# Two couples of pair sums per quad added up on GpSimd ahead of the denominator matmuls

## The chip, the cores and the metric

The kernel runs on 8 cores of one Trainium2 chip. Each core has one batch entry and a quarter of its 1,024 tokens, 256 rows, and all cores run the same program on their own rows, with no exchange between them. The metric is the device time of the slowest core in microseconds.

## The reference

A block of four parts on x (2 x 1024 x 512, float32) with a context ctx of 2 x 2048 x 512: a one-head cross attention, a low-rank mixture of experts with a gate, a 16-head cross attention with a mask over the context, and a low-rank feed-forward part. The change lies in the third part:

```python
q = _split_heads(query @ Wq + bq)          # 16 heads of 32
k = _split_heads(key @ Wk + bk)            # key = value = ctx, 2048 rows
v = _split_heads(value @ Wv + bv)
logits = jnp.einsum('bhqd,bhkd->bhqk', q, k) * scale + mask * NEG
attn = jax.nn.softmax(logits, axis=-1)
out = jnp.einsum('bhqk,bhkd->bhqd', attn, v)
```

The softmax's denominator, the sum of exp(logit - shift) over the 2,048 context rows for each head and query row, is what the change adds up in another way.

## The kernel before

The program has three stages: the first attention, the experts and the projections of keys and values (`first_stage`), the 16-head attention (`second_stage`, about 200 to 310 us), and the output projection with the feed-forward part (`third_stage`). Each engine runs its own list of instructions in the order in which it is written and waits on semaphores; nothing reorders them.

In `second_stage` the 16 heads go in 4 quads (u = 0 to 3) of 4 heads. A quad has 16 steps g, one for each 128 context rows. Step g is: TensorE computes the scores of 4 heads against 128 context rows (`second(g)`, line 1296), ScalarE takes the exponential of 128 x 1024 of them into one of four buffers (line 1159, the profile calls them exps), and TensorE multiplies them with the values (`values(g)`, line 1308), adding up in the PSUM bank BOTH. Two steps make a period p, so that a quad has 8 periods (QP) and the kernel 32.

The denominators: for pair j (the two steps of period j), GpSimd adds the two exponential tiles into `pair_sum[j % 2]` (line 1137), and TensorE multiplies that with a matrix of ones (`sum_pair(j)`, line 1315), adding up over the quad beside the values in BOTH. That is for quads 0 to 2, pairs 0 to 23 (POOL_PAIRS). In the last quad VectorE makes the pair sums (line 1199) and also adds them two and two (line 1203), and TensorE takes one sum in two periods.

TensorE's order in a period p: `second(2p)`, some tiles of the first pass of the next quad, `second(2p+1)`, more such tiles, `visit(p-1)` and again tiles. A tile of the first pass (line 1102) is 128 x 512 scores whose maxima VectorE takes (line 1238); the three banks for them are reused in turn, so each tile waits for the reduction of the tile three before. In quads 0 to 2 most periods have 5 tiles, the last two and the first one of a quad 2 or 3. `visit(p)` is `values(2p)`, `values(2p+1)` and `sum_pair(p)`. So visit j comes one period after the pair's exponentials are made, and the next pair's exponentials end at about the time of visit j.

GpSimd's list: for each j wait for the exponentials of steps 2j and 2j+1, wait until `pair_sum[j % 2]` has been used (`pair_used(j - 2)`), add; and at the third pair of a quad, after its add, also the scaling of the quad before (line 1143). ScalarE's exponential g waits for pair (g - 4) // 2, as it overwrites that buffer. VectorE takes the reciprocals of a finished quad's denominators in four chunks in the second period of the next quad (line 1213), between the reductions.

Of the kernel before, what the change touches and what calls it, by code (L numbers as in the profile page):

```python
# [11 lines left out]
ALU = mybir.AluOpType  # L12
# [21 lines left out]
QUADS = H // HPQ  # L34
# [123 lines left out]
def cols(c):  # L158
    return slice(c * P, (c + 1) * P)
# [836 lines left out]
PERIODS, QP = STEPS // 2, KT // 2  # L996
CHUNKS = 4
MOVE_AT, INVERT_AT, SCALE_AT, BIAS_AT = 0, 1, 2, 3
LAST_SUMS = [(j, j + 1) for j in range(PERIODS - QP, PERIODS, 2)]
LAST_PAIR = PERIODS - 1  # L1000
POOL_PAIRS = PERIODS - QP
LED = 3
QUAD1_SLOTS = {p: (2, 2, 1) for p in range(6)}
LATER_SLOTS = {-2: (0, 1, 1), -1: (1, 1, 1), 0: (1, 1, 1), 1: (1, 2, 1), 2: (2, 2, 1), 3: (2, 2, 1), 4: (2, 2, 1),
# [4 lines left out]
def first_pass_order():  # L1009
# [5 lines left out]
    for u in range(1, QUADS):  # L1015
# [4 lines left out]
        if u == 1:  # L1020
            before, tiles = tiles[:LED], tiles[LED:]
        assert len(places) >= len(tiles)
# [3 lines left out]
    return before, beside  # L1026


def second_stage(nc, d, s, sh, m, sem):

    ps = sh.ps
    FIRST, SECOND, BOTH, LAST_SUM = (0, 1, 4), (2, 5), 7, 4
    k_aug, q_aug, v_sb, probs, pair_sum, o_all = m.k_aug, m.q_aug, m.v_sb, m.exps, m.pair_sum, m.o_all
# [7 lines left out]
    shift_step, shift_moved = sem("shift_step"), sem("shift_moved")  # L1041
    second_done, exp_done, values_done = sem("second_done"), sem("exp_done"), sem("values_done")
    pair_added, pair_by_dve, group_added = sem("pair_added"), sem("pair_by_dve"), sem("group_added")
    sums_done, both_moved, inverted = sem("sums_done"), sem("both_moved"), sem("inverted")
    o_scaled, o_biased, last_step = sem("o_scaled"), sem("o_biased"), sem("last_step")
    sh.first_read, sh.exp_done, sh.last_step, sh.o_biased = first_read, exp_done, last_step, o_biased
# [7 lines left out]
    def pair_ready(j):  # L1054

        return (pair_added, j + 1) if j < POOL_PAIRS else (pair_by_dve, j - POOL_PAIRS + 1)

    def pair_used(j):


        if j < POOL_PAIRS:
            return sums_done, j + 1
        i, second_of_two = divmod(j - POOL_PAIRS, 2)
        return (sums_done, POOL_PAIRS + i + 1) if second_of_two else (group_added, i + 1)

    def load_head(sp, head):

# [63 lines left out]
    def gpsimd(pool):  # L1131
        for j in range(POOL_PAIRS + SCALE_AT + 1):
            if j < POOL_PAIRS:
                pool.wait_ge(exp_done, 2 * j + 2)
                if j >= 2:
                    pool.wait_ge(*pair_used(j - 2))
                nc.gpsimd.tensor_tensor(pair_sum[j % 2][:, :, :], probs[2 * j % P_SLOTS][:, :, :],  # L1137
                                        probs[(2 * j + 1) % P_SLOTS][:, :, :], ALU.add).then_inc(pair_added, 1)
            if j % QP == SCALE_AT and j >= QP:
                u = j // QP - 1  # L1140
                pool.wait_ge(inverted, CHUNKS * (u + 1))
                pool.wait_ge(both_moved, u + 1)
                nc.gpsimd.tensor_tensor(o_all[:, u, :], both[:, 0:OWN], inverse[:, :], ALU.mult).then_inc(o_scaled, 1)

    def scalar(act):
        def move_both(u):
            act.wait_ge(values_done, (u + 1) * KT)
            act.wait_ge(sums_done, (u + 1) * QP)
            if u > 0:
                act.wait_ge(o_scaled, u)  # L1150
            nc.scalar.activation(both[:, :], ps[:, BOTH, :], ACT.Copy).then_inc(both_moved, 1)

        for g in range(STEPS):
            act.wait_ge(second_done, g + 1)
            if g >= P_SLOTS:
                act.wait_ge(values_done, g - P_SLOTS + 1)
                act.wait_ge(*pair_ready((g - P_SLOTS) // 2))
            at = SECOND[g % 2]
            nc.scalar.activation(probs[g % P_SLOTS][:, :, :].rearrange("p (a b) q -> p a (b q)", a=2),  # L1159
                                 ps[:, at:at + 2, :], ACT.Exp).then_inc(exp_done, 1)  # L1160
            if g % 2 == 1 and g >= KT:
                u, at = g // KT - 1, g % KT // 2
                if at == MOVE_AT:
                    move_both(u)
                elif at == BIAS_AT:
                    act.wait_ge(o_scaled, u + 1)
                    nc.scalar.activation(o_all[:, u, :], o_all[:, u, :], ACT.Identity, bias=m.bv1[:, u:u + 1]
                                         ).then_inc(o_biased, 1)

    def vector(dve):  # L1170
# [24 lines left out]
        def add_pairs(j):  # L1195

            dve.wait_ge(exp_done, 2 * j + 2)
            dve.wait_ge(*pair_used(j - 2))
            v.tensor_tensor(pair_sum[j % 2][:, :, :], probs[2 * j % P_SLOTS][:, :, :],
                            probs[(2 * j + 1) % P_SLOTS][:, :, :], ALU.add).then_inc(pair_by_dve, 1)  # L1200
            if j % 2 == 1:
                dve.wait_ge(*pair_ready(j))
                v.tensor_tensor(pair_sum[j % 2][:, :, :], pair_sum[(j - 1) % 2][:, :, :], pair_sum[j % 2][:, :, :], ALU.add
                                ).then_inc(group_added, 1)
# [10 lines left out]
        def divide_last():  # L1215

            u = QUADS - 1
            dve.wait_ge(sums_done, POOL_PAIRS + len(LAST_SUMS))
            dve.wait_ge(o_scaled, u)
            for t in range(QT):  # L1220
                v.reciprocal(inverse[:, cols(t)], ps[:, LAST_SUM, cols(t)]).then_inc(last_step, 1)
                dve.wait_ge(values_done, STEPS)
                dve.wait_ge(last_step, 3 * t + 1)
                v.tensor_tensor(o_all[:, u, cols(t)], ps[:, BOTH, cols(t)], inverse[:, cols(t)], ALU.mult
                                ).then_inc(last_step, 1)
                dve.wait_ge(last_step, 3 * t + 2)
                v.tensor_scalar(o_all[:, u, cols(t)], o_all[:, u, cols(t)], m.bv1[:, u:u + 1], None, ALU.add
                                ).then_inc(last_step, 1)
# [19 lines left out]
        for p in range(PERIODS):  # L1248
# [8 lines left out]
            if POOL_PAIRS <= p < LAST_PAIR:  # L1257
                add_pairs(p)
        divide_last()

    def tensor(pe):
# [38 lines left out]
        def values(g):  # L1300
            u, kt = divmod(g, KT)
            if kt == 0:
                pe.wait_ge(sh.act_done, ACT_AT[("v", NCH - 1, CT - 1)])
                if u > 0:
                    pe.wait_ge(both_moved, u)
            pe.wait_ge(exp_done, g + 1)
            for h in range(HPQ):
                last = mm(ps[h * HD:(h + 1) * HD, BOTH, 0:OWN], v_sb[kt // CT][:, kt % CT, (u * HPQ + h) * HD:(u * HPQ + h + 1) * HD],  # L1308
                          probs[g % P_SLOTS][:, h, :], start=(kt == 0), stop=(kt == KT - 1), skip_group_check=True)
            last.then_inc(values_done, 1)  # L1310

        def add_up(exps, bank, at, begin, end):

            for h in range(HPQ):
                last = mm(ps[h * HD:(h + 1) * HD, bank, at:at + OWN], ones[:, 0:HD], exps[:, h, :], start=begin, stop=end,  # L1315
                          skip_group_check=True)
            return last

        def sum_pair(j):

            pe.wait_ge(*pair_ready(j))
            add_up(pair_sum[j % 2], BOTH, OWN, False, j % QP == QP - 1).then_inc(sums_done, 1)

        def sum_last(i):

            j = LAST_SUMS[i][-1]
            pe.wait_ge(group_added, i + 1)
            add_up(pair_sum[j % 2], LAST_SUM, 0, i == 0, False).then_inc(sums_done, 1)

        def visit(p):  # L1330

            values(2 * p)
            values(2 * p + 1)
            if p < POOL_PAIRS:
                sum_pair(p)
            elif p > POOL_PAIRS + 1 and p % 2 == 0:
                sum_last((p - POOL_PAIRS) // 2 - 1)

# [13 lines left out]
        for p in range(PERIODS):  # L1352
            second(2 * p)
            for x in beside[p][0]:
                first(x)
            second(2 * p + 1)
            for x in beside[p][1]:
                first(x)
            if p > 0:
                visit(p - 1)  # L1360
            for x in beside[p][2]:
                first(x)
        last_visit()

    return sync, gpsimd, scalar, vector, tensor


# [169 lines left out]
def build(nc, d, out):  # L1537
# [4 lines left out]
    with ExitStack() as ctx:  # L1542
# [7 lines left out]
        sh.act_done, sh.dve_done, sh.pool_done = sem("act_done"), sem("dve_done"), sem("pool_done")  # L1550
        sh.const_ready, sh.w_loaded = sem("const_ready"), sem("w_loaded")
        second = second_stage(nc, d, s, sh, m, sem)
        stages = [first_stage(nc, d, s, sh, m, sem), second, third_stage(nc, d, out, sh, m, sem)]
        block = ctx.enter_context(nc.Block())
# [67 lines left out]
```

## Time and profile before

| | us |
|---|---|
| time, median of 3 runs (343.11, 343.18, 358.58) | 343.18 |
| the profiled execution's own time | 343.34 |
| its span on the slowest core, core 3 | 341.6 |
| spans of the 8 cores | 340.4 to 341.6 |
| TensorE busy (matmul) | 326.1, 95% |
| VectorE busy | 222.7, 65% |
| ScalarE busy | 149.3, 44% |
| GpSimd busy | 116.8, 34% |

In the profile PE is TensorE's matmuls, PEld its weight loads, DVE VectorE, ACT ScalarE and POOL GpSimd. A float32 matmul with 32 columns of weights shows as two records, so the 4 matmuls of a `sum_pair` are 8 records. The granted TensorE clock was 0.998 to 1.000 of full speed on all cores.

### The profile page before, as it was taken

To read this page: it belongs to the slowest core of one execution; us is meant where nothing else is said; L and a number is where in the kernel's file an instruction comes from. 1 tells how busy PE (TensorE), PEld (TensorE's weight loads), DVE (VectorE), ACT (ScalarE), POOL (GpSimd) and SP (SyncE) were. 2 spreads that over 40 slices of the span, in tenths; PEclk is the share of its full clock that TensorE was granted. 3 is DMA by queue.
4 is the path that set the end of the run, shared out by engine and by line. 5 is a ranking of instruction groups with operands and counts; after the bars stand their busy time and mean duration, and the time that the engine had idled before them with its cause. 6 is when DMAs were issued, how large, how long until landed. Compare 5 with 4: busy or idle time off the path is not lost.

```text
span 341.6 us, 6286 instructions; the slowest of 8 cores (340.4 to 341.6 us)
## 1 busy us (share of the span) xinstructions
PE 326.1 (95%) x2373; PEld 256.1 (75%) x2373; DVE 222.7 (65%) x380; ACT 149.3 (44%) x234; POOL 116.8 (34%) x97
## 2 busy tenths in 40 slices
PE   2999999999998999999999999999999999999896
PEld 2888989898898988677888766666666666664795
DVE  5393843788739672634648898888887983885411
ACT  1383414404936361051321134465556565982463
POOL 6030300100792252570300007667657757200400
PEclk9999999999999999999999999999999999999999
DMA  7998998698999089850746118109506960000001
GB/s 166 305 310 295 123 229 260 158 170 206 132 279 244 31 175 223 196 113 0 160 103 146 50 54 187 38 15 231 128 2 149 319 183 0 2 2 0 4 16 48
DMA packets 24046, 46.56 MB, mean 136 GB/s; under 512 B 4778, under 2 KB 7850, under 8 KB 22332
## 3 DMA queue, kind: packets, MB, share of 16 engines
q1 hardware_dynamic: 23724, 46.14, 56.3%
q8 instruction: 20, 0.33, 0.5%
q14 instruction: 10, 0.08, 0.1%
q10 hardware_dynamic: 292, 0.01, 0.1%
HBM read 34.03 MB, written 8.93 MB: 126 GB/s over the span
## 4 chain that ended last, share of the span: by engine, by line
PE 76%; DMA 8%; DVE 7%; ACT 3%; issue 2%; POOL 2%; SPq 1%; DVEq 0%; ACTq 0%; POOLq 0%
PE ps L165 15%; PE ps L917 12%; PE ps L1102 9%; PE ps L1308 8%; PE ps L1296 8%; PE ps L877 7%; PE ps L951 5%; DMA scratch_k<-k_part 5%; PE ps L1315 3%; DMA w_k<-in_wk 3%; DVE part_max L1238 3%; PE ps L1509 2%; PE ps L1503 2%; PE ps L1473 2%; DVE inverse L1213 1%
## 5 line engine op out<-in xcount | busy, mean ns | idle before, releaser
L1159 ACT ACTIVATE exps<-ps 128x1024 f32<-128x1024 f32 x64 | 62.6, 1025 | 40.4 <-PE ps L1296 40.4
L1137 POOL TENSOR_TENSOR pair_sum<-exps,exps 128x1024 f32<-128x1024 f32 x24 | 57.2, 2384 | 65.4 <-ACT exps L1159 65.4
L1238 DVE TENSOR_REDUCE part_max<-ps 128x1 f32<-128x512 f32 x96 | 61.3, 681 | 12.6 <-PE ps L1102 12.2
L1102 PE MATMUL ps<-k_aug,q_aug 114*128 114x512 f32 x128 | 48.3, 430 | 1.8 <-DVE part_max L1238 0.9
L917 PE MATMUL ps<-w_kv,ctxT 128*128 128x512 f32 x192 | 48.5, 396 | 0.0
L165 PE MATMUL ps<-ctxT,w_kv 128*128 128x512 f32 x192 | 45.0, 392 | 0.0
L917 PEld LDWEIGHTS ps<-w_kv,ctxT 128*128 128x128 f32 x192 | 35.8, 188 | 8.5 <-issue 0.5
L1296 PEld LDWEIGHTS ps<-q_aug,k_aug 114*128 114x128 f32 x256 | 36.9, 188 | 6.8 <-issue 2.5
L165 PEld LDWEIGHTS ps<-ctxT,w_kv 128*128 128x128 f32 x192 | 35.6, 188 | 7.3
L1296 PE MATMUL ps<-q_aug,k_aug 114*128 114x256 f32 x256 | 40.2, 286 | 0.0
L1102 PEld LDWEIGHTS ps<-k_aug,q_aug 114*128 114x128 f32 x128 | 23.0, 188 | 16.1 <-DVE part_max L1238 12.0
L1308 PE MATMUL ps<-exps,v_sb 128*32 128x256 f32 x512 | 34.4, 385 | 0.0
L588 ACT ACTIVATE v_sb<-ps 128x512 f32<-128x512 f32 x16 | 9.6, 599 | 48.0 <-PE ps L917 48.0
L585 ACT ACTIVATE k_part<-ps,bk 128x512 fp32r<-128x512 f32 x16 | 10.9, 689 | 32.1 <-PE ps L165 19.2
L165 PE MATMUL ps<-folded,ctxT 128*128 128x258 f32 x192 | 23.9, 283 | 0.2 <-DVE k_part L737 0.2
L165 PEld LDWEIGHTS ps<-folded,ctxT 128*128 128x128 f32 x192 | 23.5, 189 | 0.7 <-DVE k_part L737 0.4
L737 DVE SCALAR_TENSOR_TENSOR k_part<-ps,bk,k_part 128x512 fp32r<-128x512 f32 x16 | 11.8, 740 | 18.7 <-ACT k_part L585 12.3
L785 DVE TENSOR_REDUCE early_max<-ps 128x1 f32<-128x1024 f32 x16 | 19.5, 1224 | 5.2 <-PE ps L1102 5.2
L1308 PEld LDWEIGHTS ps<-exps,v_sb 128*32 128x32 f32 x512 | 13.5, 109 | 12.4 <-issue 4.9
L951 PE MATMUL ps<-exps_high,ctx_high 128*128 128x258 f32 x64 | 18.3, 286 | 1.1 <-DVE ctx_low L758 1.1
L951 PE MATMUL ps<-exps_high,ctx_low 128*128 128x258 f32 x64 | 18.1, 282 | 0.0
L951 PE MATMUL ps<-exps_low,ctx_high 128*128 128x258 f32 x64 | 18.0, 282 | 0.0
(199 smaller groups left out, 491.5 us busy)
## 6 DMA issues: line engine op xcount, KB each, us to landing
k_aug<-scratch_k SPq DMA_DIRECT2D x48, 256.0 KB
scratch_k<-k_part SPq DMA_DIRECT2D x32, 256.0 KB, 8.7
stage<-in_ctxT SPq DMA_DIRECT2D x4, 1024.0 KB, 18.6
stage<-in_ctx SPq DMA_DIRECT2D x4, 1024.0 KB, 11.5
q_aug<-q_part SPq DMA_DIRECT2D x48, 32.0 KB, 1.9
k_aug<-rows SPq DMA_DIRECT2D x10, 128.0 KB
w_q_v<-in_wq0T SPq DMA_DIRECT2D x4, 256.0 KB, 6.7
w_k<-in_wk SPq DMA_DIRECT2D x1, 1024.0 KB, 11.3
```

Source lines behind the costliest of these rows:

```text
L165: last = nc.tensor.matmul(out, w, x, start=(k == 0), stop=(k == len(pairs) - 1))
L737: v.scalar_tensor_tensor(out=k_part[1][slot % K_SLOTS][:, :], in0=ps[:, bank(step), :], scalar=bk1[:, step[2]:step[2] + 1], in1=k_part[0][ ...
L785: v.tensor_reduce(m.early_max[:, i // 2, i % 2:i % 2 + 1], ps[:, at:at + 2, :].rearrange("p n k -> p (n k)"), AX_X, ALU.max).then_inc(dve_ ...
L877: last = mm(out, w, x, start=(k == 0), stop=(k == len(pairs) - 1))
L917: last = mm(out, w, x, start=(j == 0), stop=(j == len(pairs) - 1))
L951: last = mm(ps[:, c, 0:NT], rows[a][:, k, cols(c)], exps[b][:, k, :], start=(n + k + i == 0), stop=(n == NCH - 1 and k == CT - 1 and i == ...
L1102: return nc.tensor.matmul(out, q_aug[u][:, h, cols(t)], k_aug[(u * HPQ + h) % HEAD_SLOTS][:, n * 512:(n + 1) * 512], start=True, stop=True)
L1137: nc.gpsimd.tensor_tensor(pair_sum[j % 2][:, :, :], probs[2 * j % P_SLOTS][:, :, :], probs[(2 * j + 1) % P_SLOTS][:, :, :], ALU.add).then_ ...
L1159: nc.scalar.activation(probs[g % P_SLOTS][:, :, :].rearrange("p (a b) q -> p a (b q)", a=2), ps[:, at:at + 2, :], ACT.Exp).then_inc(exp_do ...
L1238: v.tensor_reduce(part_max[:, h * QT + t, n:n + 1], ps[:, bank, :], AX_X, ALU.max).then_inc(first_read, 1)
L1296: last = mm(ps[:, SECOND[g % 2] + h // 2, h % 2 * OWN:(h % 2 + 1) * OWN], k_aug[(u * HPQ + h) % HEAD_SLOTS][:, cols(kt)], q_aug[u][:, h, : ...
L1308: last = mm(ps[h * HD:(h + 1) * HD, BOTH, 0:OWN], v_sb[kt // CT][:, kt % CT, (u * HPQ + h) * HD:(u * HPQ + h + 1) * HD], probs[g % P_SLOTS ...
```

## The change

GpSimd adds the pair sum of period 8u to that of period 8u+1 and the one of 8u+4 to that of 8u+5, in quads 0 to 2 (POOL_GROUPS). The added tile replaces the second pair's. TensorE then takes one sum for each such couple, in the visit after the second pair's (8u+2 and 8u+6), ahead of that visit's own pair. Visits 8u, 8u+1, 8u+4 and 8u+5 hold no sum, 8u+2 and 8u+6 hold two, 8u+3 and 8u+7 hold one as before. The last quad is not changed. The rest of the diff is the counting of the semaphores.

```diff
--- before.py
+++ after.py
@@ -999,6 +999,7 @@
 LAST_SUMS = [(j, j + 1) for j in range(PERIODS - QP, PERIODS, 2)]
 LAST_PAIR = PERIODS - 1
 POOL_PAIRS = PERIODS - QP
+POOL_GROUPS = (0, 4)
 LED = 3
 QUAD1_SLOTS = {p: (2, 2, 1) for p in range(6)}
 LATER_SLOTS = {-2: (0, 1, 1), -1: (1, 1, 1), 0: (1, 1, 1), 1: (1, 2, 1), 2: (2, 2, 1), 3: (2, 2, 1), 4: (2, 2, 1),
@@ -1026,6 +1027,28 @@
     return before, beside
 
 
+def group_of(j):
+
+
+
+    return next((j % QP - at + 1 for at in POOL_GROUPS if 0 <= j % QP - at < 2), 0)
+
+
+def groups_before(j):
+    return sum(group_of(i) == 2 for i in range(j))
+
+
+def sums_in_visit(p):
+
+
+    due = [p - 1] if p > 0 and group_of(p - 1) == 2 else []
+    return due + ([p] if group_of(p) == 0 else [])
+
+
+SUMS = [j for p in range(POOL_PAIRS) for j in sums_in_visit(p)]
+QUAD_SUMS = len(SUMS) // (QUADS - 1)
+
+
 def second_stage(nc, d, s, sh, m, sem):
 
     ps = sh.ps
@@ -1041,6 +1064,7 @@
     shift_step, shift_moved = sem("shift_step"), sem("shift_moved")
     second_done, exp_done, values_done = sem("second_done"), sem("exp_done"), sem("values_done")
     pair_added, pair_by_dve, group_added = sem("pair_added"), sem("pair_by_dve"), sem("group_added")
+    pool_group_added = sem("pool_group_added")
     sums_done, both_moved, inverted = sem("sums_done"), sem("both_moved"), sem("inverted")
     o_scaled, o_biased, last_step = sem("o_scaled"), sem("o_biased"), sem("last_step")
     sh.first_read, sh.exp_done, sh.last_step, sh.o_biased = first_read, exp_done, last_step, o_biased
@@ -1059,9 +1083,9 @@
 
 
         if j < POOL_PAIRS:
-            return sums_done, j + 1
+            return (pool_group_added, groups_before(j) + 1) if group_of(j) == 1 else (sums_done, SUMS.index(j) + 1)
         i, second_of_two = divmod(j - POOL_PAIRS, 2)
-        return (sums_done, POOL_PAIRS + i + 1) if second_of_two else (group_added, i + 1)
+        return (sums_done, len(SUMS) + i + 1) if second_of_two else (group_added, i + 1)
 
     def load_head(sp, head):
 
@@ -1136,6 +1160,10 @@
                     pool.wait_ge(*pair_used(j - 2))
                 nc.gpsimd.tensor_tensor(pair_sum[j % 2][:, :, :], probs[2 * j % P_SLOTS][:, :, :],
                                         probs[(2 * j + 1) % P_SLOTS][:, :, :], ALU.add).then_inc(pair_added, 1)
+                if group_of(j) == 2:
+                    pool.wait_ge(pair_added, j + 1)
+                    nc.gpsimd.tensor_tensor(pair_sum[j % 2][:, :, :], pair_sum[(j - 1) % 2][:, :, :],
+                                            pair_sum[j % 2][:, :, :], ALU.add).then_inc(pool_group_added, 1)
             if j % QP == SCALE_AT and j >= QP:
                 u = j // QP - 1
                 pool.wait_ge(inverted, CHUNKS * (u + 1))
@@ -1145,7 +1173,7 @@
     def scalar(act):
         def move_both(u):
             act.wait_ge(values_done, (u + 1) * KT)
-            act.wait_ge(sums_done, (u + 1) * QP)
+            act.wait_ge(sums_done, (u + 1) * QUAD_SUMS)
             if u > 0:
                 act.wait_ge(o_scaled, u)
             nc.scalar.activation(both[:, :], ps[:, BOTH, :], ACT.Copy).then_inc(both_moved, 1)
@@ -1215,7 +1243,7 @@
         def divide_last():
 
             u = QUADS - 1
-            dve.wait_ge(sums_done, POOL_PAIRS + len(LAST_SUMS))
+            dve.wait_ge(sums_done, len(SUMS) + len(LAST_SUMS))
             dve.wait_ge(o_scaled, u)
             for t in range(QT):
                 v.reciprocal(inverse[:, cols(t)], ps[:, LAST_SUM, cols(t)]).then_inc(last_step, 1)
@@ -1318,7 +1346,10 @@
 
         def sum_pair(j):
 
-            pe.wait_ge(*pair_ready(j))
+            if group_of(j) == 2:
+                pe.wait_ge(pool_group_added, groups_before(j) + 1)
+            else:
+                pe.wait_ge(*pair_ready(j))
             add_up(pair_sum[j % 2], BOTH, OWN, False, j % QP == QP - 1).then_inc(sums_done, 1)
 
         def sum_last(i):
@@ -1332,7 +1363,8 @@
             values(2 * p)
             values(2 * p + 1)
             if p < POOL_PAIRS:
-                sum_pair(p)
+                for j in sums_in_visit(p):
+                    sum_pair(j)
             elif p > POOL_PAIRS + 1 and p % 2 == 0:
                 sum_last((p - POOL_PAIRS) // 2 - 1)
 
```

## Rows read from the trace of the kernel before

**Rows 1.** The page, part 1: busy us, share of the span, instructions

```profile
PE 326.1 (95%) x2373; PEld 256.1 (75%) x2373; DVE 222.7 (65%) x380; ACT 149.3 (44%) x234; POOL 116.8 (34%) x97
```

**Rows 2.** Busy time by stretch, quads 0 and 1; us then instructions per engine

```profile
core 3: us, PE busy (x) PEld busy (x) DVE busy (x) ACT busy (x) POOL busy (x), PEclk, DMA share, GB/s
205.00:233.80 28.80, 28.80 (x289) 18.97 (x289) 24.61 (x39) 15.94 (x17) 19.07 (x8) 1.00 0.44 97
233.80:263.00 29.20, 28.75 (x297) 18.95 (x289) 23.97 (x41) 16.63 (x18) 19.78 (x9) 1.00 0.49 110
```

**Rows 3.** Groups by line, 185 to 300 us: busy, mean ns, idle before, releaser

```profile
L1137 POOL TENSOR_TENSOR pair_sum<-exps,exps 128x1024 f32<-128x1024 f32 x24 | 57.2, 2384 | 65.4 <-ACT exps L1159 65.4
```

**Rows 4.** Timeline, last quad, weight loads: start us, us, engine, line, [idle before]

```profile
296.96 0.59 PEld L1308 LDWEIGHTS ps<-exps,v_sb 128*32 128x32 f32 x16
...
297.64 0.35 PEld L1315 LDWEIGHTS ps<-pair_sum,ones 128*32 128x32 f32 x8
...
298.40 1.00 PEld L1296 LDWEIGHTS ps<-q_aug,k_aug 114*128 114x128 f32 x8 [0.41 <-issue]
...
299.54 0.59 PEld L1308 LDWEIGHTS ps<-exps,v_sb 128*32 128x32 f32 x16
...
300.54 1.17 PEld L1296 LDWEIGHTS ps<-q_aug,k_aug 114*128 114x128 f32 x8 [0.41 <-ACT exps L1159]
```

**Rows 5.** Timeline, end of quad 2, pair 22 and visit 22

```profile
285.81 2.39 POOL L1137 TENSOR_TENSOR pair_sum<-exps,exps 128x1024 f32<-128x1024 f32 x1 [1.44 <-ACT exps L1159]
...
286.83 0.59 PEld L1308 LDWEIGHTS ps<-exps,v_sb 128*32 128x32 f32 x16
...
288.25 0.64 PE L1315 MATMUL ps<-pair_sum,ones 128*32 128x256 f32 x8 [0.34 <-POOL pair_sum L1137]
...
288.82 1.00 PEld L1296 LDWEIGHTS ps<-q_aug,k_aug 114*128 114x128 f32 x8 [0.41 <-issue]
```

**Rows 6.** Timeline, quad 0: pairs 1 and 5, visits 2 and 6

```profile
208.30 2.38 POOL L1137 TENSOR_TENSOR pair_sum<-exps,exps 128x1024 f32<-128x1024 f32 x1 [0.61 <-ACT exps L1159]
...
215.49 0.59 PEld L1308 LDWEIGHTS ps<-exps,v_sb 128*32 128x32 f32 x16 [0.24 <-issue]
...
223.80 2.38 POOL L1137 TENSOR_TENSOR pair_sum<-exps,exps 128x1024 f32<-128x1024 f32 x1 [1.45 <-ACT exps L1159]
...
229.35 0.59 PEld L1308 LDWEIGHTS ps<-exps,v_sb 128*32 128x32 f32 x16 [0.25 <-issue]
...
230.24 0.61 PE L1315 MATMUL ps<-pair_sum,ones 128*32 128x256 f32 x8
```

**Rows 7.** Timeline, quad 1: pairs 9 and 13, visits 10 and 14

```profile
237.08 2.39 POOL L1137 TENSOR_TENSOR pair_sum<-exps,exps 128x1024 f32<-128x1024 f32 x1 [0.87 <-ACT exps L1159]
...
244.44 0.59 PEld L1308 LDWEIGHTS ps<-exps,v_sb 128*32 128x32 f32 x16 [0.25 <-issue]
...
252.80 2.38 POOL L1137 TENSOR_TENSOR pair_sum<-exps,exps 128x1024 f32<-128x1024 f32 x1 [1.46 <-ACT exps L1159]
...
258.59 0.59 PEld L1308 LDWEIGHTS ps<-exps,v_sb 128*32 128x32 f32 x16 [0.25 <-issue]
```

**Rows 8.** Timeline, quad 2: pairs 17 and 21, visit 18

```profile
266.30 2.40 POOL L1137 TENSOR_TENSOR pair_sum<-exps,exps 128x1024 f32<-128x1024 f32 x1 [0.87 <-ACT exps L1159]
...
273.66 0.59 PEld L1308 LDWEIGHTS ps<-exps,v_sb 128*32 128x32 f32 x16 [0.25 <-issue]
...
281.99 2.39 POOL L1137 TENSOR_TENSOR pair_sum<-exps,exps 128x1024 f32<-128x1024 f32 x1 [1.45 <-ACT exps L1159]
```

**Rows 9.** Timeline, quad 1, period 9: VectorE's reductions and TensorE's wait

```profile
239.48 2.42 DVE L1238 TENSOR_REDUCE part_max<-ps 128x1 f32<-128x512 f32 x4
...
240.16 0.19 PEld L1102 LDWEIGHTS ps<-k_aug,q_aug 114*128 114x128 f32 x1 [0.78 <-DVE part_max L1238]
```

**Rows 10.** Lines 1143 and 1203, each by itself: ns min/median/max, first and last start

```profile
L1143 POOL TENSOR_TENSOR o_all<-bo,inverse x3: 737/740/1592, 242.9 to 294.6; 128x256 f32<-128x256 f32 x3
...
L1203 DVE TENSOR_TENSOR pair_sum<-pair_sum,pair_sum x3: 1225/1225/1641, 295.6 to 304.7; 128x1024 f32<-128x1024 f32 x3
```

## The prediction

> **What bounds the kernel now.** I read the page's busy shares first. TensorE is busy for 95% of the span and GpSimd for 34% [rows 1]. That average says little about this change, which lives in the 16-head attention alone, so next come the stretches of quads 0 and 1. There TensorE is busy for 28.80 of 28.80 us and 28.75 of 29.20, and GpSimd for 19.07 and 19.78 us, two thirds [rows 2]. So in these quads TensorE's list sets the pace. The groups by line then tell what GpSimd does: 24 pair adds of 2.384 us, each after an idle time that the exponentials end [rows 3]. GpSimd is never behind on average. What counts is one add at a time, so the rest is read from the timeline: when a pair add starts, when the visit that uses it comes, and how much lies between.
>
> The timeline has one place where the two meet already. At the end of quad 2 the pair add of period 22 runs from 285.81 to 288.20, and TensorE, whose visit began at 286.83, starts its sum only at 288.25 [rows 5]. GpSimd's add is on the path there, and a handoff costs 0.05 us.
>
> **What the change takes from TensorE.** In the last quad visits with and without a sum stand side by side. With one it is 298.40 - 296.96 = 1.44 us from the first value load to the next score load, without one 300.54 - 299.54 = 1.00 us [rows 4]. A sum costs TensorE 0.44 us. Each couple takes two sums out (its two own visits) and puts one into the visit after. For six couples that is 6 x 0.44 = 2.64 us net if TensorE sets the pace at every one.
>
> At two of them it does not. In the second period of quads 1 and 2 VectorE takes four reciprocals between its reductions. In quad 1 its last four reductions run on to 241.90 (239.48 + 2.42), and TensorE's next tile waits 0.78 us for a reduction at 240.16 [rows 9]. A visit 8 (or 16) that ends 0.44 us sooner only lengthens that wait, which is the longer of the two. So couples 8/9 and 16/17 gain 0.44 at visit 9 (17) and pay it back at visit 10 (18): nothing. The other four gain 0.44 each: **-1.76 us**.
>
> **What it adds on GpSimd.** Six adds of 128x1024 from two tiles of SBUF, the output over one of the inputs. The trace has no such add on GpSimd. The nearest row is the pair add of the same size, type and number of inputs, 2.39 us [rows 3, 5], and I take that: on VectorE the same add in place (line 1203) has a median of 1.225 us [rows 10], so the form has no odd price there. Bounds: from below VectorE's 1.23 us for it; from above GpSimd's 128x256 scaling at 0.74 us, four times over, 2.96 us [rows 10].
>
> The Trainium skill speaks against such a move: GPSIMD Engine Reference, section 4.1 Engine selection, puts two-input elementwise work at about twice VectorE's time on GpSimd. The trace agrees, with 2.39 against 1.23 us. By that rule the add would be 2 x 1.23 = 2.46 us, and the sum below some 0.2 us higher.
>
> **Where it lies on the path.** GpSimd's list is in order, so behind the couple's add stands the next pair's add, and behind that the visit with two sums. The chain from the start t of the couple's second pair add: pair add, wait for its own semaphore, couple's add, next pair add, handoff to TensorE. That is 3 x 2.39 + 3 x 0.05 = t + 7.32 us, provided that the next pair's exponentials are there by then (the couple's add ends 4.88 us after t, and the pairs start some 3.6 us apart: 28.8 us over 8 [rows 2], 285.81 - 281.99 = 3.82 at the last couple [rows 5, 8]). In the visit TensorE wants the first sum 0.89 us after its value loads begin (230.24 - 229.35) [rows 6], the second 0.44 later, at 1.33. The visit itself comes 0.88 us earlier than before, since two sums are gone ahead of it. (At 10 and 18 it is 0.44, as above.) In times of the trace of before, each couple by itself:
>
> - couple 0/1: ready at 208.30 + 7.32 = 215.62, wanted at 215.49 - 0.88 + 1.33 = 215.94 [rows 6]. Hidden, 0.32 us to spare.
> - 4/5: ready at 223.80 + 7.32 = 231.12, wanted at 229.35 - 0.88 + 1.33 = 229.80 [rows 6]. TensorE waits **1.32 us**. The periods here have 2 or 3 first-pass tiles where the earlier ones have 5, so the visits come closer together.
> - 8/9: ready at 237.08 + 7.32 = 244.40, wanted at 244.44 - 0.44 + 1.33 = 245.33 [rows 7]. Hidden, 0.93 to spare. The scaling behind it adds 0.74 us [rows 10] and ends at 245.1; the next pair's sum is wanted a period later.
> - 12/13: ready at 252.80 + 7.32 = 260.12, wanted at 258.59 - 0.88 + 1.33 = 259.04 [rows 7]. It waits **1.08 us**.
> - 16/17: ready at 266.30 + 7.32 = 273.62, wanted at 273.66 - 0.44 + 1.33 = 274.55 [rows 8]. Hidden.
> - 20/21: ready at 281.99 + 7.32 = 289.31 [rows 8], wanted at 286.83 - 0.88 + 1.33 = 287.28 [rows 5]. It waits 2.03 us, where before it waited 288.25 - 286.83 - 0.89 = 0.53. More by **1.50 us**.
>
> The couple's own sum, the first of the visit, is not late: at 4/5 it is ready at 223.80 + 2 x 2.44 = 228.68 and wanted at 229.36. ScalarE's wait for the pair adds does not bite first, as the exponential held back is that of a later period, which TensorE's stall delays anyway. VectorE's reductions and the DMAs have nothing to do in the stalls that would give the time back, since TensorE's list behind them stays as long. After the last quad-2 visit VectorE's own pair adds begin, with the exponentials, later by the same amount, so no further cost.
>
> **The sum.** -1.76 + 1.32 + 1.08 + 1.50 = +2.14 us. The profiled execution's own time is 343.34 us (span 341.6 and 1.7 around it), so 345.5; it lies 0.16 above the median of 343.18, against which it is **345.3 us**, 0.6% slower. A change within 2% is about what a measurement of this kernel can't tell from none.
>
> **The rivals.**
>
> *Hidden, and faster.* GpSimd keeps up and the freed slots are paid out. For it: quad 0 needs 19.07 + 2 x 2.44 = 23.95 us of GpSimd in 28.80 [rows 2]. Against: that is the mean, and the last periods of a quad have not that room. It decides if the couple's add takes under about 2.39 - 1.32 = 1.07 us. Then -1.76: 341.4 us. With VectorE's 1.23 us each chain is 1.16 shorter, the stalls 0.16, 0 and 0.34 more than before, together -1.26: 341.9 us. Chance 0.14.
>
> *In between.* The couple's add costs 1.3 to 2.0 us, or the chain's parts overlap more than the rows show (a wait for its own semaphore that costs nothing, a next add whose start is hidden). Each 0.1 us less takes 0.3 off the sum: 342.2 to 344.2. Chance 0.15.
>
> *Contention, and slower by over 2%.* At 294.6 GpSimd's scaling took 1.59 us in place of 0.74, and VectorE's add of 295.6 took 1.64 in place of 1.23 [rows 10]. They overlap, and both read two SBUF tiles. If the couple's adds were stretched by the same 1.592 / 0.740 they would take 5.1 us. Each us over 2.39 is paid at all six couples once 0.32 and 0.93 are used up: with 2.7 more, 6 x 2.7 - 0.32 - 2 x 0.93 = 14.0 us, together 359.3. It passes 2% (6.9 us) where the add takes 3.6 us or more. Against: in quads 0 to 2 VectorE reduces from PSUM and takes reciprocals of one tile, and the pair adds beside that show 2.38 to 2.40 us throughout. Chance 0.05. The Trainium skill (GPSIMD Engine Reference, section 8 Key points) names VectorE instructions with two SBUF inputs as one that contends with GpSimd; the rows agree.
>
> **How the numbers follow.** The forecast has 0.66, the three rivals 0.14, 0.15 and 0.05. The forecast's own range: down to 344.2 with a 2.0 us add, up, with 2.96, by 3 x 0.57 + 0.25 (couple 0/1 late by then) = 1.96, to 347.3. The range takes in both rivals below: 341.4 to 347.3. Faster by over 2% (under 336.3) would need more than all six savings, 0.01. Slower by over 2% (above 350.0) is contention, 0.05. Within 2%: 0.94.
>
> **What would show it.** In the profile after: sums at line 1315 fewer by 6 x 8 = 48 records; GpSimd's six new adds near 2.39 us each; TensorE idle before the second sum of visits 6, 14 and 22, put down to GpSimd's pair add, of 1.3, 1.1 and 2.0 us, and none at visits 2, 10 and 18; visits without a sum 1.00 us from first value load to the next load. From the start of pair add 1 to that of pair 22 the kernel should be slower by no more than about 1 us, and the rest should come at visit 22. The forecast is wrong if the new adds are far from 2.39 us, if the visits without a sum save less than 0.44 us, or if a stall also shows at visits 2, 5, 13 or 21.

## The result, and the profile after

The changed kernel takes 348.55 us (median) against 343.23 for the one before; the ratio is 1.0153, with a 95% interval of 1.0139 to 1.0167. The forecast was 345.3 us within 341.4 to 347.3: the direction is right, but 2.1 us were forecast and 5.3 us measured, and 348.55 lies above the range. The profiled execution took 348.39 us.

Part 1 and the start of part 2 of the page after, on core 5, the slowest:

```profile
span 346.7 us, 6196 instructions; the slowest of 8 cores (342.9 to 346.7 us)
PE 327.0 (94%) x2325; PEld 255.3 (74%) x2325; DVE 229.9 (66%) x380; ACT 150.1 (43%) x234; POOL 131.0 (38%) x103
```

TensorE has the 48 matmul records fewer that were forecast (2373 to 2325), GpSimd six instructions and 14.2 us more [rows 1]. But VectorE, on which the change puts nothing, is busy 7 us more with the same 380 instructions. And the cores, which lay 340.4 to 341.6 before, now lie 342.9 to 346.7. Both have to be explained.

The groups by line of the same core, 185 to 300 us (columns as in [rows 3]):

```profile
L1161 POOL TENSOR_TENSOR pair_sum<-exps,exps 128x1024 f32<-128x1024 f32 x24 | 57.2, 2384 | 56.9 <-ACT exps L1187 50.0 <-PE ps L1343 6.1
...
L1165 POOL TENSOR_TENSOR pair_sum<-pair_sum,pair_sum 128x1024 f32<-128x1024 f32 x6 | 14.2, 2373 | 0.5
...
L1216 DVE SCALAR_TENSOR_TENSOR shift<-row_max,shift_hi 128x8 f32<-128x8 f32 x4 | 7.2, 1792 | 0.0
```

GpSimd's new add takes 2.373 us, as taken over from the pair add. The surprise is the third row: a VectorE instruction on 128x8 elements, line 1188 before and 1216 after, with a mean of 1.8 us. It and two more small steps split the row maxima of the next quad into the shift that TensorE turns (`turn_shift`) before the next quad's scores. That line alone in both kernels, before first (ns min/median/max):

```profile
L1188 DVE SCALAR_TENSOR_TENSOR shift<-row_max,shift_hi x4: 160/162/164, 200.0 to 284.6; 128x8 f32<-128x8 f32 x4
```

and after, on core 5:

```profile
L1216 DVE SCALAR_TENSOR_TENSOR shift<-row_max,shift_hi x4: 161/2332/2343, 198.7 to 287.3; 128x8 f32<-128x8 f32 x4
```

Three of four take 2.33 us where 0.16 is their work. The timeline after of quad 0, core 3, shows with what they coincide:

```profile
221.24 2.39 POOL L1161 TENSOR_TENSOR pair_sum<-exps,exps 128x1024 f32<-128x1024 f32 x1 [1.44 <-ACT exps L1187]
...
222.17 1.48 DVE L1213 TENSOR_SCALAR shift_hi<-row_max 128x8 fp32r<-128x8 f32 x1
...
223.69 0.17 DVE L1215 COPY shift<-shift_hi 128x8 f32<-128x8 f32 x1
223.70 2.37 POOL L1165 TENSOR_TENSOR pair_sum<-pair_sum,pair_sum 128x1024 f32<-128x1024 f32 x1
223.77 2.33 DVE L1216 SCALAR_TENSOR_TENSOR shift<-row_max,shift_hi 128x8 f32<-128x8 f32 x1
...
226.22 0.13 PEld L1295 LDWEIGHTS ps<-ident,shift 128*112 128x112 f32 x1 [1.47 <-issue]
226.22 2.37 POOL L1161 TENSOR_TENSOR pair_sum<-exps,exps 128x1024 f32<-128x1024 f32 x1
226.25 0.29 PE L1295 MATMUL ps<-ident,shift 128*112 128x128 f32 x1 [1.29 <-DVE shift L1216]
...
227.88 1.07 PE L1336 MATMUL ps<-exps,v_sb 128*32 128x256 f32 x16
...
228.77 1.05 PE L1343 MATMUL ps<-pair_sum,ones 128*32 128x256 f32 x16
```

The first of the three (line 1213) starts inside pair add 5 and ends when that ends, at 223.65. The copy (1215) then slips into the gap of 0.07 us between GpSimd's two adds. The last one (1216) starts 0.07 us after the couple's add and ends with it, at 226.1. Only then can TensorE's turn go: 1.29 us idle, after which the next tile waits again. The two sums of visit 6, by contrast, run as one block at 228.77 without a wait. TensorE stands still at another place than was forecast, 2.5 us ahead of visit 6's sums (226.25 against 228.77), and by the time it comes to the second sum the pair add is done.

**Two parts of the 5.3 us.** The cores start the stage at slightly different times, so I take from each the stretch from the start of the first pair add to the end of its span. Before, it is 136.14 to 136.30 us on all eight. After, four cores have 139.72 to 139.79, three 140.92 to 141.06, and core 5 has 142.70. In the windows of 5 us, core 3 shows a granted clock of 1.00 throughout; core 5 does not (columns as in [rows 2]):

```profile
220.00:225.00 5.00, 5.00 (x51) 3.08 (x50) 4.89 (x9) 3.73 (x4) 3.47 (x3) 1.00 0.02 5
225.00:230.00 5.00, 3.50 (x28) 2.26 (x32) 4.94 (x5) 2.23 (x3) 4.29 (x2) 0.90 0.12 29
230.00:235.00 5.00, 5.00 (x52) 2.91 (x47) 2.81 (x5) 1.76 (x2) 2.38 (x1) 0.76 1.03 239
235.00:240.00 5.00, 5.00 (x48) 3.31 (x41) 3.91 (x8) 3.12 (x5) 3.85 (x2) 1.00 1.00 226
...
290.00:295.00 5.00, 5.00 (x45) 2.75 (x43) 1.23 (x1) 1.26 (x2) 3.68 (x2) 0.66 0.01 3
```

TensorE is busy for 3.50 of 5 us around the late turn, and the mean granted clock is 0.90 in that window and 0.76 in the next: a mix of the levels 2.4 and 1.2 GHz. The 16 value records there take 1.70 us in place of 1.07. So there are 3.5 us on every core (139.74 - 136.2), and 1.2 to 1.5 us more for each fall of the clock, on the cores that have one (core 4: starts at 205.24, 141.06 later is 346.3). Core 5 has two. In every run of 347.8 to 348.6 us the slowest of the eight is a core with a mean clock of 0.993 or 0.988. All falls stand behind the turns of quad 0 and quad 2, with waits of 1.3 and 1.5 us; behind quad 1's turn, with 1.03 to 1.08 us, there is none.

### The profile page after: what moved, and what is told of

Its sections match the earlier page's. It is cut to its first block, busy times and chain, and to the rows that moved or that the text cites. A ratio compares the mean times of both kernels' runs of the same rounds, so it can differ in the third digit from the quotient of the medians.

```text
span 346.7 us, 6196 instructions; the slowest of 8 cores (342.9 to 346.7 us)
## 1 busy us (share of the span) xinstructions
PE 327.0 (94%) x2325; PEld 255.3 (74%) x2325; DVE 229.9 (66%) x380; ACT 150.1 (43%) x234; POOL 131.0 (38%) x103
## 4 chain that ended last, share of the span: by engine, by line
PE 80%; DVE 11%; DMA 3%; ACT 2%; issue 1%; POOL 1%; SPq 1%; DVEq 0%; ACTq 0%
PE ps L165 21%; PE ps L917 12%; PE ps L1126 9%; PE ps L1336 8%; PE ps L877 7%; PE ps L1324 6%; PE ps L951 5%; DVE part_max L1266 4%; PE ps L1343 3%; DMA w_k<-in_wk 3%; PE ps L1541 2%; PE ps L1535 2%; PE ps L1505 2%; DVE shift L1216 2%; DVE inverse L1241 1%
## 5 line engine op out<-in xcount | busy, mean ns | idle before, releaser
L1336 PE MATMUL ps<-exps,v_sb 128*32 128x256 f32 x512 | 35.9, 398 | 0.0
```

## The experiments

**Theory A:** VectorE's three small shift steps can't work on SBUF while GpSimd's add runs; two adds back to back hold them for 2.3 us more, and the turn is late. **Rival B:** the adds cost wherever they stand. **Rival C:** GpSimd's chain to the second sum is as late as the turn, as forecast, and either would do. **Theory D:** the clock falls because of TensorE's idle stretch. The two chips that ran e1 to e4 and e5 to e8 have a lower clock in the first stage, in all kernels (the kernel before takes 360.6 us there), so the same loss gives a slightly smaller ratio. There is no trace of the kernel before from them. The stretch compares: there the clock is 1.00 but for the falls, and the kernel of e7 has 134.92 to 135.00 us on one of these chips and 134.91 to 135.01 on the chip of e9 to e11 (e10).

| kernel | ratio to before (95%) | stretch from the first pair add, us; cores with a clock of 1.00 there | others |
|---|---|---|---|
| before | 1 | 136.14 to 136.30 | none |
| changed | 1.0153 (1.0139 to 1.0167) | 139.72 to 139.79 | 4 cores, 140.92 to 142.70 |
| e1, couples 8u only | 0.9986 (0.9972 to 1.0000) | 135.68 to 135.81 | none |
| e2, couples 8u+4 only | 1.0151 (1.0132 to 1.0171) | 140.12, 140.32 | 6 cores, 141.39 to 141.81 |
| e3, shift steps swapped | 1.0141 (1.0120 to 1.0163) | 139.75, 139.78 | 6 cores, 141.04 to 141.46 |
| e4, no couple adds | 0.9964 (0.9951 to 0.9976) | 134.42 to 134.58 | none |
| e5, couple add held | 1.0138 (1.0118 to 1.0157) | 139.67 to 139.73 | 5 cores, 141.27 to 141.33 |
| e6, adds only | 1.0082 (1.0068 to 1.0096) | 139.20 to 139.40 | none |
| e7, couples 8u+2 only | 0.9964 (0.9951 to 0.9976) | 134.92 to 135.00 | none |
| e8, wait filled | 1.0096 (1.0081 to 1.0112) | 139.74 to 139.93 | none |
| e9, couples 8u and 8u+2 | 0.9996 (0.9987 to 1.0005) | 136.09 to 136.21 | none |

### e1 and e2: the couples one kind at a time

```diff
-POOL_GROUPS = (0, 4)
+POOL_GROUPS = (0,)      # e1
+POOL_GROUPS = (4,)      # e2
```

> Only the couples 8u/8u+1, three in all; those at 8u+4 are undone. Theory A (the loss is VectorE's two small shift steps of the turn, held up behind GpSimd's back-to-back adds of pairs 8u+4 and 8u+5): nothing is left that can stall, the gain is the 0.44 us of couple 0/1 alone, as 8/9 and 16/17 lie where VectorE sets the pace: 0.4 us under the kernel before, ratio 0.999, no core at a lower clock than before. Rival B (GpSimd's six adds cost time wherever they stand): half of the loss stays, 2 to 3 us above the kernel before.

> Only the couples 8u+4/8u+5. Theory A: the whole loss stays, and more by the 0.44 us that couple 0/1 gave: 5 to 6 us above the kernel before, ratio 1.015 to 1.018, shift steps of 2.33 us and TensorE idle 1.3 to 1.5 us ahead of each turn, some cores with a clock of 0.993 or less. Rival B: 2 to 3 us above.

e1: 136.2 to 135.76, the 0.44 us of one couple. e2: all of the loss, 0.4 to 0.6 us more than the changed kernel on cores of full clock. Rival B falls: the three adds at 8u cost nothing, the three at 8u+4 everything. e1 also confirms that couples 8/9 and 16/17 give nothing, as VectorE sets the pace beside them.

### e3: the subtraction ahead of the copy

```diff
-            v.tensor_copy(shift_parts[:, :, 0], ...)
             v.scalar_tensor_tensor(out=shift_parts[:, :, 1], ...)
+            v.tensor_copy(shift_parts[:, :, 0], ...)
```

> The changed kernel with VectorE's last two shift steps in the other order: the subtraction of two SBUF tiles (128x8, 0.16 us) ahead of the copy of one. In the profile of the changed kernel the subtraction comes 0.06 us after the couple's add has begun on GpSimd and takes 2.33 us. Theory A: in the copy's place it slips in before the couple's add, the turn is not late, and the stall moves to the second sum of visits 6 and 14 (1.3 and 1.1 us, ready by the chain of three adds): some 1.3 us under the changed kernel by that, more if no core's clock falls: 345 to 347. If the copy is held up instead, no change. Rival C (the late turn only hides that GpSimd's chain is as late): within 0.3 us of the changed kernel, 348.5.

Nothing gained, but the two lines changed roles. First the subtraction (now line 1215), then the copy (line 1218), of the kernel e3, core 1:

```profile
L1215 DVE SCALAR_TENSOR_TENSOR shift<-row_max,shift_hi x4: 167/168/169, 217.1 to 305.8; 128x8 f32<-128x8 f32 x4
```

```profile
L1218 DVE COPY shift<-shift_hi x4: 164/2343/2353, 217.2 to 305.9; 128x8 f32<-128x8 f32 x4
```

It isn't the operation with two inputs alone that is slow: whichever comes second, 0.07 us after GpSimd has begun, waits until GpSimd ends. My expectation that the turn would then be on time was wrong, but it named that case ("if the copy is held up instead, no change").

### e5: GpSimd waits for the shift steps

```diff
                     pool.wait_ge(pair_added, j + 1)
+                    if j % QP == 5:
+                        pool.wait_ge(shift_step, (j // QP + 2) * SHIFT_STEPS)
```

> The changed kernel, GpSimd's couple add of pairs 8u+4/8u+5 waiting for the four shift steps of VectorE. In the run before, swapping the last two steps let the first in and held the second (the copy, 2.34 us): any SBUF-to-SBUF step of VectorE seems to wait while GpSimd's add runs. Theory A with this in it: with the couple's add held about 0.4 us, all shift steps take under 0.3 us beyond the first's wait, TensorE isn't idle ahead of the turn, and the second sum of visits 6 and 14 becomes the wait, 1.7 us each (chain 7.32 + 0.4 us), so the loss stays within 0.5 us of the changed kernel: ratio to the kernel before 1.012 to 1.016. If the late turn alone were the loss, 0.996.

The turn is on time now, and this is what the forecast had described, in the timeline of e5, core 7:

```profile
242.40 0.17 DVE L1218 SCALAR_TENSOR_TENSOR shift<-row_max,shift_hi 128x8 f32<-128x8 f32 x1
242.71 2.40 POOL L1167 TENSOR_TENSOR pair_sum<-pair_sum,pair_sum 128x1024 f32<-128x1024 f32 x1 [0.46 <-DVE shift L1218]
243.31 0.13 PEld L1297 LDWEIGHTS ps<-ident,shift 128*112 128x112 f32 x1
...
245.25 4.68 POOL L1161 TENSOR_TENSOR pair_sum<-exps,exps 128x1024 f32<-128x1024 f32 x2
...
247.65 0.16 PEld L1345 LDWEIGHTS ps<-pair_sum,ones 128*32 128x32 f32 x8 [2.08 <-POOL pair_sum L1161]
247.65 0.64 PE L1345 MATMUL ps<-pair_sum,ones 128*32 128x256 f32 x8 [1.60 <-POOL pair_sum L1161]
```

The subtraction takes 0.17 us, the turn doesn't wait, and TensorE is idle 1.60 us ahead of the second sum of visit 6 instead. The stretch is 139.7, the same as in the changed kernel. So A and C are both true in part: the shift is the wait that binds in the changed kernel, and behind it stands the chain of three adds. But e5 pays for its own mending. The hold keeps the couple's add back, 0.46 us in the row above, and the chain from the start of pair add 5 to the second sum is 7.78 us here (239.87 to 247.65). In the changed kernel it can be read in quad 2, where that sum waits: 7.40 us (282.23 to 289.63, core 3). Without these 0.38 us, three times, the stretch would be some 2.4 us over the kernel before. That is an estimate, not a run. It lies close to the forecast's 2.14, so the chain was worked out about rightly, and the held step costs the other 1.1 us.

### e4 and e6: each side alone

e4 leaves out the couple adds, so that the first pair of each couple is missing from the denominators:

```diff
                 if group_of(j) == 2:
-                    pool.wait_ge(pair_added, j + 1)
-                    nc.gpsimd.tensor_tensor(pair_sum[j % 2][:, :, :], ...)
```

> The changed kernel without the six couple adds: TensorE's six sums per quad stay, the first pair of each couple is left out of the denominators, so this is the freed TensorE time alone. Prediction's term: four couples give 0.44 us each and two nothing: -1.76, 341.5 us (ratio 0.995). If the freed time were worth nothing, 343.2; if each couple gave it, 340.6.

e6 is the kernel before with six adds of no use behind the same pairs:

```diff
+                if j % QP in (1, 5):
+                    pool.wait_ge(*pair_used(j - 1))
+                    pool.wait_ge(pair_added, j + 1)
+                    nc.gpsimd.tensor_tensor(pair_sum[(j - 1) % 2][:, :, :], pair_sum[(j - 1) % 2][:, :, :],
+                                            pair_sum[j % 2][:, :, :], ALU.add).then_inc(extra_added, 1)
+                    pool.wait_ge(extra_added, j // 4 + 1)
```

> The kernel before with six more adds of the couples' form and place on GpSimd, their result used by nobody (the buffer is written over by the next pair); TensorE keeps its eight sums per quad. The cost side alone. Theory A: shift steps of 2.33 us; a turn comes 0.88 us later in TensorE's list than in the changed kernel, so the wait ahead of it is 1.5 - 0.9 = 0.6 us, and what is left of the chain at the second sum 0.3 us: about 0.9 us in each of three quads, 2.5 to 3 us in all, ratio 1.007 to 1.009, and fewer cores with a lowered clock as the waits are shorter. If the adds cost their full 2.39 us each: 14 us, ratio 1.04.

e4: 134.49 - 136.20 = -1.7 us, the forecast's -1.76; by quad it is -0.85, -0.42 and -0.44. (The ratio of the whole kernel gives 1.3 us, and its interval just leaves out the expected 0.995. Where the other 0.4 us go is not shown.) e6: +3.1 us on every core, with a clock of 1.00 on all. With less taken from TensorE the waits are shorter and no clock falls. The two sides add to +1.4, not to the +3.5 of the changed kernel. That is no contradiction: TensorE waits for a GpSimd and VectorE chain that does not move, so the 0.88 us that two freed visits give ahead of it lengthen the wait. What the change saves at 8u+4 is given back there in full. In quads 0 and 1 it costs more than that, as the sum that is put in stands behind the wait: e2, with the couples at 8u+4, has +1.53 and +1.31 us there, e6 +1.0 and +0.93. In quad 2 both have 1.1 to 1.2.

### e8: the wait filled

```diff
             if x[0] == "turn":
+                for _ in range(FILL):     # 6
+                    score_tile(ps[:, bank, :], x[1] - 1, 0, 0, 0)
                 last = turn_shift(x[1], bank)
```

> The changed kernel with six more score matmuls (about 0.235 us each, into the bank that the turn then overwrites, results unused) ahead of TensorE's wait for the shift: they lie in its 1.5 us of idle time. Theory D (TensorE's idle stretch there lets the granted clock fall on some cores, and the slowest core pays 1.3 to 1.6 us for each fall): the clock of all cores is that of the kernel before, and the slowest core is 1 to 2 us faster than in the changed kernel, ratio 1.009 to 1.012. If the clock falls for another reason: 1.014 to 1.016, as now.

The six extra matmuls and the turn behind them, e8, core 0:

```profile
242.91 1.54 PE L1127 MATMUL ps<-k_aug,q_aug 114*128 114x512 f32 x6
...
244.28 0.13 PEld L1296 LDWEIGHTS ps<-ident,shift 128*112 128x112 f32 x1 [0.26 <-DVE shift L1217]
```

The stretch is 139.74 to 139.93 on all eight cores, and no core has a lowered clock in it. Six matmuls more per quad, of no use, make the kernel faster: the loss is 3.5 us (0.0096 of 360.55) where the change has 5.3 and, in e11, 4.9. Theory D stands: the clock fell because TensorE did nothing ahead of the turn, and the fall is most of the loss over 3.5 us. e5 says the same with the wait at another place. Five of its eight cores fall, all in quad 2, behind a wait of 1.85 us at 308.27; core 7:

```profile
305.00:310.00 5.00, 2.99 (x36) 1.60 (x28) 0.37 (x1) 1.34 (x3) 4.86 (x3) 0.96 0.00 0
310.00:315.00 5.00, 5.00 (x50) 2.47 (x49) 2.41 (x4) 3.38 (x5) 0.55 (x1) 0.70 0.00 0
```

Behind its waits of 1.6 and 1.3 us in quads 0 and 1 no core falls, so the length of the wait alone does not decide. e6, with waits of up to 0.8 us, has no fall.

### e7 and e10: the couples where there is room

```diff
-POOL_GROUPS = (0, 4)
+POOL_GROUPS = (2,)
```

> One couple per quad, pairs 8u+2 and 8u+3: its GpSimd adds stand between periods with 5 first-pass tiles and end ahead of the shift steps. Chain of 7.32 us from the start of pair 3's add (216.13 in the trace of before): 223.45, wanted by visit 4 at 223.16 - 0.88 + 1.33 = 223.61, hidden by 0.16. Each gives 0.44 us: -1.3 us, ratio 0.996, no stall at sums or turns, clock as in the kernel before.

> The kernel with one couple per quad at pairs 8u+2/8u+3 once more, on the chip of this call, beside the one above: ratio 0.996 as before if the 1.3 us do not depend on the chip.

e10 gave 0.9959 (0.9945 to 0.9973), median 341.98 against 343.11, and a stretch of 134.91 to 135.01: on both chips 1.2 us less than before, where three couples at 0.44 make 1.3. It is the fastest of the kernels that compute everything, faster than both.

### e9 and e11: two couples per quad, both early

```diff
-POOL_GROUPS = (0, 4)
+POOL_GROUPS = (0, 2)
```

> As many couples as the change has, two per quad, but 8u/8u+1 and 8u+2/8u+3: the same six sums per quad on TensorE and the same six adds on GpSimd, all ahead of the short periods and of the shift steps. GpSimd works without a pause from pair 8u+1 to 8u+4: five adds more than the first, 6 x 2.39 plus handoffs = 14.6 us from the start of pair 1's add at 208.30 in the trace of before, 222.9, wanted by visit 4 at 223.16 - 1.32 + 1.33 = 223.17: hidden by 0.3 at most, so small waits may show there. Theory A: 0.88 us gained in quad 0, 0.44 in quads 1 and 2, less up to 0.2 us of wait each: -1.1 to -1.8 us, ratio 0.995 to 0.997. If it is the amount of GpSimd's work and not its place: 1.015, as in the changed kernel.

> The changed kernel on the chip of this call: ratio 1.014 to 1.016 to the kernel before, as first measured.

e11 gave 1.0143 (1.0123 to 1.0162), the change once more, with a stretch of 139.70 to 139.95 us on seven cores and 141.0 on the one whose clock falls. e9 does the same work on both engines, six sums per quad and six adds in all, and is no slower than before: 0.9996. So place matters, not amount. But it isn't 1.1 to 1.8 us faster either, and the miss teaches something. Timeline of e9, core 2 for GpSimd:

```profile
210.27 2.39 POOL L1165 TENSOR_TENSOR pair_sum<-pair_sum,pair_sum 128x1024 f32<-128x1024 f32 x1
212.80 2.39 POOL L1161 TENSOR_TENSOR pair_sum<-exps,exps 128x1024 f32<-128x1024 f32 x1
215.82 2.40 POOL L1161 TENSOR_TENSOR pair_sum<-exps,exps 128x1024 f32<-128x1024 f32 x1 [0.63 <-PE ps L1343]
218.30 2.38 POOL L1165 TENSOR_TENSOR pair_sum<-pair_sum,pair_sum 128x1024 f32<-128x1024 f32 x1
```

and core 7 for TensorE:

```profile
223.55 0.64 PE L1343 MATMUL ps<-pair_sum,ones 128*32 128x256 f32 x8 [0.34 <-POOL pair_sum L1161]
```

I had taken GpSimd to go without a pause. The couple's sum lies in the buffer that pair 3 needs, and TensorE reads it only in visit 2, a period later than a pair's own sum, so pair add 3 waits 0.63 us for TensorE. The chain comes out as much later, and the visit is 224.12 - 221.70 = 2.42 us from its value loads to the next score loads, where two sums should make it 1.88: 0.54 us, three times, nearly all of what 0.88 + 0.44 + 0.44 had brought.

## Why the prediction was right or wrong, step by step

**What bounds the kernel: right.** TensorE sets the pace, and GpSimd's share on average says nothing.

**What the change takes from TensorE: right.** 0.44 us for each of four couples, nothing at the two beside VectorE's reciprocals: -1.76 forecast, -1.7 in e4. e1 and e2 confirm its parts.

**The new add's price: right.** 2.39 us taken, 2.373 measured, and six of them.

**Where it lies on the path: this step failed.** It asked who waits for GpSimd through a semaphore, and found TensorE's second sum. It did not ask who else needs what GpSimd holds while it adds. The sentence "VectorE's reductions and the DMAs have nothing to do in the stalls that would give the time back" looked for work that could shorten a stall, not for one that could make one, and left out VectorE's shift steps, which stand exactly behind the last reductions of a quad. So TensorE was stopped at the turn, ahead of visit 6, instead of in it, and the turn has more behind it (a tile, a score group, the values) than the second sum. By quad on core 3, from pair add 0 to 8, from 8 to 16, and from 16 to the end: 29.61, 30.51 and 79.62 us, where core 3 had 28.51, 29.24 and 78.55 before. That is +1.10, +1.27 and +1.07 against forecasts of +0.44, +0.64 and +1.06. The term is short by 0.66 and 0.63 us in quads 0 and 1. In quad 2 its size is right but not its place: TensorE waits 1.53 us at the turn and 0.20 at the second sum, where 2.03 were forecast at the sum alone. The chain of adds still ends last there, so the size is no accident.

Two signs that the prediction named say the same. No wait for GpSimd stands at the second sum of visits 6 and 14, where 1.3 and 1.1 us were to show. And from pair add 1 to pair add 22 the cores of full clock are 3.5 us slower (77.51 us before and 81.04 after on core 3), where "no more than about 1 us" was to show; that sign was too small by the prediction's own chain too, as pair add 22 starts 4.88 us after pair add 21 in it and 3.82 before.

The trace of before had the sign. The first shift step of quad 0, at its line then, 1185:

```profile
L1185 DVE TENSOR_SCALAR shift_hi<-row_max x4: 172/172/1468, 199.7 to 284.3; 128x8 fp32r<-128x8 f32 x4
```

```profile
224.73 1.47 DVE L1185 TENSOR_SCALAR shift_hi<-row_max 128x8 fp32r<-128x8 f32 x1
```

One of four took 1.468 us in place of 0.172; it ran during pair add 5 (223.80 to 226.18) [rows 6] and ended with it, at 226.20. It cost nothing there, as the turn came 2 us later, and so it didn't show in any wait. A maximum eight times the median, on an engine beside the one that gets more work, is the row to follow up.

**The rival of contention: right cause, wrong victim.** It had GpSimd's add stretched by VectorE, by the ratio of 1.592 to 0.740 [rows 10], and dismissed it as VectorE reduces from PSUM and takes reciprocals of one tile. But the subtraction among the shift steps reads two SBUF tiles. GpSimd's adds stayed at 2.36 to 2.40 us; VectorE's steps were held, and a copy of one tile as much as a subtraction of two (e3). The Trainium skill has the rule: SBUF — State Buffer, section "SBUF: two separate sides", says that VectorE, in a 2-port perf mode or with two SBUF inputs, and GpSimd share one pair of ports under an exclusive lock, held for the whole instruction, and that the loser is blocked fully. The traces agree: every held step ends within 0.1 us of GpSimd's add. Whether the copy and the first step run in such a mode, no trace here shows. By that rule a 0.16 us instruction costs up to 2.4 us.

**The clock: not in the prediction at all.** It was put at nothing without a reason, and is most of the difference between +3.5 us on a core of full clock and the +5.3 of the median: 1.2 to 1.5 us for one fall. In the kernel before, with one wait of 0.5 us [rows 5], the clock was 0.998 to 1.000; the prediction did not ask what its own three waits of 1.1 to 2.0 us would do.

**The two misses in size.** Of the 3.2 us that are missing from the forecast, the late turn is 1.1 (by e5) to 1.3 (0.66 + 0.63) and a fall of the clock 1.2 to 1.5. The last 0.4 to 0.9 us stay open; two falls on one core, as on core 5, and the cores' different starts are not told apart in the medians. The remark that a change within 2% can hardly be told from none does not hold either: the interval here is 0.14% to either side.

**The other rivals.** Hidden, and in between: no, the chain was as long as worked out, 7.40 us against 7.32.

## What to carry to other kernels

Before work is given to an engine with time to spare, list not only who waits for its result but also who shares a port or a buffer with it, and look there for instructions whose maximum is far over their median. Back-to-back adds on GpSimd leave VectorE a gap of 0.07 us, in which one step slips in while the next is held for a whole add; the single add of the kernel before held a step too, and it cost nothing. And a saving on the pacing engine ahead of a fixed wait is worth nothing, while an idle stretch of 1.5 us on TensorE can cost as much again in its clock: move such a saving to a place with room (e7, 1.2 us faster) rather than take more of it.

## What the runs showed of the hardware

- VectorE's copy and subtraction from SBUF to SBUF on 128x8 elements take 0.15 to 0.18 us alone, and 2.33 to 2.38 us when they start 0.07 us after a GpSimd add of 128x1024. A scaling (tensor_scalar) that starts inside the add ends with it too (1.48 us in place of 0.17). The order of arrival decides for these, not the size. But not every instruction is held: the reduction of row maxima (128x8 from 128x32, SBUF to SBUF) at 223.05 in e9, core 7, took 0.19 us while GpSimd's add ran, and the reductions from PSUM 0.63 to 0.69 us as ever.
- TensorE's granted clock fell to a mix of its two levels behind waits of 1.3 us (quad 0) and 1.5 us (quad 2) inside a dense stretch, and of 1.85 us in e5, on some cores and not on others of the same run (4 of 8 in the changed kernel, 1 in e11, 6 in e2 and e3, 5 in e5). Each fall cost 1.2 to 1.7 us. Behind waits of 1.0 to 1.1 us (quad 1), of 0.8 us (e6), filled ones (e8) and the waits of 1.3 and 1.6 us in e5 no core of eight showed it. What decides between the cores stays open.
